# Three stages of a vision tower rebuilt at once: SiLU by table and D*u by matmul in Mamba, softmax sums by a second set of products in top-16 attention, relu attention in five overlapped steps

## The edit

In Mamba ScalarE computes both SiLUs with its own function straight from PSUM, with a load of the function's table before and of the old table after; it also takes the copies that split B and C into bf16 parts. D*u becomes a matmul with a diagonal matrix into the sum over states, and the product with the gate moves from GpSimd to VectorE. In top-16 attention a second set of products with ones gives the softmax sums where they are needed, so that the swap, one of two output products, one copy and the GpSimd product fall away; one product on VectorE comes in. Relu attention is written anew: five images are in flight, scores are also computed turned (keys on partitions), with the row maximum subtracted by matmul, so that nothing is transposed, and the centring and gains of both norms are in the matrices. The classes that only the old form used are gone. The core of the diff, Mamba, top-16 and relu attention (TensorE, ScalarE, VectorE) in this order:

```diff
+                    nc.vector.tensor_scalar(diag[:, h, :], c.ident[:, :], c.col("D", h), None, ALU.mult)
...
-                    yield 10
-                    pool.wait_ge(r["yd"], m + 1)
-                    pool.wait_ge(r["out"], m)
-                    nc.gpsimd.tensor_tensor(yg[:, :, :], yd[:, :, :], sres[:, s], ALU.mult).then_inc(r["yg"], 1)
+                    yield 0
...
-                        pe.wait_ge(r["yd"], m)
+                        pe.wait_ge(r["yg"], m)
                         pe.wait_ge(r["mo"], m)
+                        for h in range(HALF):
+                            nc.tensor.matmul(py[:, h, :], diag[:, h, :], u_[:, s, h, :], start=(h == 0), stop=False)
                     for n_ in range(n0, n0 + n):
                         last = nc.tensor.matmul(py[:, 0:HALF, :], c.ident[:, :], dA[:, :, n_, 1:LT],
-                                                start=(n_ == 0), stop=(n_ == S - 1))
+                                                start=False, stop=(n_ == S - 1))
...
-                    yield 10.2
-                    act.wait_ge(r["e1"], m + 1)
-                    nc.scalar.activation(eu[:, :, :, :], eu[:, :, :, :], ACT.Exp, scale=-1.0).then_inc(r["e"], 1)
-                    yield 10.3
-                    act.wait_ge(r["e"], m + 1)
-                    nc.scalar.activation(eu[:, :, :, :], eu[:, :, :, :], ACT.Ln, bias=c.eps[:, 3:4]).then_inc(r["lne"], 1)
-                    yield 10.4
-                    act.wait_ge(r["lne"], m + 1)
-                    nc.scalar.activation(eu[:, :, :, :], eu[:, :, :, :], ACT.Exp, scale=-1.0).then_inc(r["rec"], 1)
-                    yield 24.1
+                    yield 8.5
+                    nc.scalar.preload_act_table_set(SILU_SET)
+                    act.wait_ge(r["proj"], m + 1)
+                    old(act, r["yg"], m - 1)
+                    for h in range(HALF):
+                        last = nc.scalar.activation(u_[:, s, h, :], pa[:, h, 0:NT], ACT.Silu, bias=c.col("conv_b", h))
+                    last.then_inc(r["u"], 1)
+                    act.wait_ge(r["res"], m + 1)
+                    nc.scalar.activation(sres[:, s], pr[:, :, 0:NT], ACT.Silu).then_inc(r["sres"], 1)
+                    nc.scalar.preload_act_table_set(LN_SETS)
+                    yield 14.0
+                    act.wait_ge(r["bc"], m + 1)
+                    old(act, pbs["rows"], (m - 1) * 2 * NG)
+                    nc.scalar.activation(bc3[:, s, :], pr[0:PARTS * 2 * S, 0, 0:NT], ACT.Copy).then_inc(r["hi"], 1)
...
+                    yield 17
+                    act.wait_ge(r["rest"], m + 1)
+                    nc.scalar.activation(r2[:, :], r1[:, :], ACT.Copy).then_inc(r["mid"], 1)
+                    act.wait_ge(r["mid"], m + 1)
+                    nc.scalar.activation(bc3[2 * S:4 * S, s, :], r2[2 * S:4 * S, :], ACT.Copy).then_inc(r["spread"], 1)
...
-                    yield 10.1
-                    dve.wait_ge(r["proj"], m + 1)
-                    for h in range(HALF):
-                        nc.vector.tensor_scalar(eu[:, 0, h, :], pa[:, h, 0:NT], c.col("conv_b", h), c.LOW, ALU.add, ALU.max)
-                    dve.wait_ge(r["res"], m + 1)
-                    nc.vector.tensor_scalar(eu[:, 1, :, :], pr[:, :, 0:NT], c.LOW, None, ALU.max).then_inc(r["e1"], 1)
-                    yield 17.5
-                    dve.wait_ge(r["rec"], m + 1)
-                    old(dve, r["yd"], m - 1)
-                    old(dve, r["yg"], m - 1)
-                    for h in range(HALF):
-                        last = nc.vector.scalar_tensor_tensor(u_[:, s, h, :], pa[:, h, 0:NT], c.col("conv_b", h), eu[:, 0, h, :], ALU.add, ALU.mult)
-                    last.then_inc(r["u"], 1)
-                    yield 17.6
-                    nc.vector.tensor_tensor(sres[:, s], pr[:, :, 0:NT], eu[:, 1], ALU.mult).then_inc(r["sres"], 1)
-                    yield 24.3
-
-                    dve.wait_ge(r["bc"], m + 1)
+                    yield 16
+                    dve.wait_ge(r["hi"], m + 1)
+                    dve.wait_ge(r["parts"], m)
                     q = 2 * S
-                    nc.vector.tensor_copy(bc3[:, s, :], pr[0:PARTS * q, 0, 0:NT]).then_inc(r["hi"], 1)
-                    yield 26.4
-                    dve.wait_ge(r["hi"], m + 1)
                     nc.vector.tensor_tensor(r1[:, :], pr[0:PARTS * q, 0, 0:NT], bc3[:, s, :], ALU.subtract).then_inc(r["rest"], 1)
-                    yield 25.84
-                    dve.wait_ge(r["rest"], m + 1)
-                    nc.vector.tensor_copy(r2[:, :], r1[:, :]).then_inc(r["mid"], 1)
-                    yield 24.6
-                    dve.wait_ge(r["mid"], m + 1)
-                    nc.vector.tensor_copy(bc3[q:2 * q, s, :], r2[q:2 * q, :])
+                    yield 19.5
+                    dve.wait_ge(r["spread"], m + 1)
                     nc.vector.tensor_tensor(bc3[2 * q:, s, :], r1[2 * q:, :], r2[2 * q:, :], ALU.subtract).then_inc(r["parts"], 1)
...
-                    dve.wait_ge(r["yg"], m)
-                    for h in range(HALF):
-                        last = nc.vector.scalar_tensor_tensor(yd[:, h, :], u_[:, s, h, :], c.col("D", h), py[:, h, :], ALU.mult, ALU.add)
-                    last.then_inc(r["yd"], 1)
+                    dve.wait_ge(r["out"], m)
+                    nc.vector.tensor_tensor(yg[:, :, :], py[:, 0:HALF, :], sres[:, s], ALU.mult).then_inc(r["yg"], 1)
...
-                    yield 8.3
-                    pool.wait_ge(r["rz"], m + 1)
-                    pool.wait_ge(r["xc"], m)
-                    nc.gpsimd.tensor_tensor(at[:, :, :], au[:, :, :], rz[:, :, :], ALU.mult).then_inc(r["at"], 1)
...
-                    pe.wait_ge(r["lnz"], m)
-                    for x in range(2):
-                        for keys, v, n in ((lo, vlo, P), (hi, vhi, KHI)):
-                            for j in range(4):
-                                h = 2 * j + x
-                                last = nc.tensor.matmul(po[32 * j:32 * j + 32, x, 0:NT], v[0:n, s, 32 * h:32 * h + 32],
-                                                        keys[0:n, s, h * NT:(h + 1) * NT], start=(n == P), stop=(n == KHI))
+                    pe.wait_ge(r["at"], m)
+                    for z in range(2):
+                        for x in range(2):
+                            for keys, v, n in ((lo, vlo, P), (hi, vhi, KHI)):
+                                for j in range(4):
+                                    h = 2 * j + x
+                                    w = ones[0:n, x, :] if z else v[0:n, s, x * P + 32 * j:x * P + 32 * j + 32]
+                                    last = nc.tensor.matmul(po[32 * j:32 * j + 32, z, 0:NT], w, keys[0:n, s, h * NT:(h + 1) * NT],
+                                                            start=(x == 0 and n == P), stop=(x == 1 and n == KHI))
                     last.then_inc(r["pv"], 1)
-                    yield 7.2
-                    pe.wait_ge(r["au"], m + 1)
-                    nc.tensor.matmul(po[:, :, 0:NT], sel[:, :], au[:, :, :], start=True, stop=True).then_inc(r["zs"], 1)
                     yield 9.5
                     pe.wait_ge(r["at"], m + 1)
                     pe.wait_ge(r["hs"], m)
-                    for x in range(2):
-                        nc.tensor.matmul(fa[:, 0:NT], wox[:, x, :], at[:, x, :], start=(x == 0), stop=False)
+                    nc.tensor.matmul(fa[:, 0:NT], wo[:, :], at[:, :], start=True, stop=False)
...
-                    nc.scalar.activation(au[:, :, :], po[:, :, 0:NT], ACT.Copy).then_inc(r["au"], 1)
-                    yield 7.6
-                    act.wait_ge(r["zs"], m + 1)
-                    nc.scalar.activation(rz[:, :, :], po[:, :, 0:NT], ACT.Ln).then_inc(r["lnz"], 1)
+                    nc.scalar.activation(rz[:, :], po[:, 1, 0:NT], ACT.Ln).then_inc(r["lnz"], 1)
                     act.wait_ge(r["lnz"], m + 1)
-                    nc.scalar.activation(rz[:, :, :], rz[:, :, :], ACT.Exp, scale=-1.0).then_inc(r["rz"], 1)
+                    nc.scalar.activation(rz[:, :], rz[:, :], ACT.Exp, scale=-1.0).then_inc(r["rz"], 1)
...
+                    yield 8.9
+                    dve.wait_ge(r["rz"], m + 1)
+                    dve.wait_ge(r["xc"], m)
+                    nc.vector.tensor_tensor(at[:, :], po[:, 0, 0:NT], rz[:, :], ALU.mult).then_inc(r["at"], 1)
...
+                    if k == 0:
+                        yield 0.0
+                        pe.wait_ge(r["q"], m)
+                        pe.wait_ge(r["vkept"], m)
+                        nc.tensor.matmul(pp[:, 0:NT], w[:, 0, :], H(m), start=True, stop=True)
+                        nc.tensor.matmul(pv[:, 0:NT], w[:, 1, :], H(m), start=True, stop=True).then_inc(r["qk"], 1)
+                        yield 6.2
+                        pe.wait_ge(r["hc"], m + 1)
+                        pe.wait_ge(r["k"], m + 1)
+                        nc.tensor.matmul(pv[:, NT:NT + P], hc[:, 0:P], w[:, 2, :], start=True, stop=True)
```

(180 more changed lines are left out.)

403 lines of the change are left out of this document (62 added, 341 removed).

## The computation

```python
# Mamba (d_inner 256, 16 states), on layer_norm(x)
xr = x @ in_proj_w
xm, res = jnp.split(xr, 2, axis=-1)
xc = silu(causal_conv4(xm, conv_w) + conv_b)
B, C = jnp.split(xc @ x_proj_w, 2, axis=-1)
delta = jax.nn.softplus(xc @ dt_proj_w + dt_proj_b)
y = selective_scan(xc, delta, A, B, C)      # h = h*exp(d*A) + d*B*u ; y = sum(h*C)
y = (y + xc * Dp) * silu(res)
return y @ out_proj_w

# top-16 attention, 8 heads
_, idx = lax.top_k(logits, 16)
attn = softmax(q . k[idx]); out = attn @ v[idx]
return out @ wo_w.T + wo_b

# relu attention, one head
q = jax.nn.relu(x @ Wq + bq) * SCALE
k = jax.nn.relu(x @ Wk + bk)
v = jax.nn.relu(x @ Wv + bv)
attn = jax.nn.softmax(jnp.einsum('bsd,btd->bst', q, k), axis=-1)
out = jax.nn.relu(jnp.einsum('bst,btd->bsd', attn, v) @ Wo + bo)
h = layernorm(h + layernorm(out) * gamma + beta)
```

## The kernel as it stood

| what | before |
|---|---|
| time, median of three runs | 12321.45 us (12317.96 to 12321.62) |
| profiled execution, its own time | 12312.6 us |
| its span in the trace | 12310.8 us |
| TensorE busy | 8929.6 us (73%) |
| VectorE busy | 7588.9 us (62%) |
| ScalarE busy | 5773.2 us (47%) |
| GpSimd busy | 5359.0 us (44%) |
| mean granted TensorE clock | 0.842 |

### Its profile

The page is one execution under the profiler, slowest core; times in us unless marked ns, Lnnn a source line. Parts: engine busy times, 40 slices in busy tenths (PEclk is TensorE's granted clock), DMA queues, the critical chain, the costliest instruction groups (busy, mean ns, idle before and its releaser), DMA issues. The chain is left out here.

```text
span 12310.8 us, 221019 instructions
## 1 busy us (share of the span) xinstructions
PE 8929.6 (73%) x62287; PEld 6653.3 (54%) x62287; DVE 7588.9 (62%) x19547; ACT 5773.2 (47%) x14503; POOL 5359.0 (44%) x6317
## 2 busy tenths in 40 slices
PE   6566666666666678888887888888878888853673
PEld 3455555555555456666665555555545555752442
DVE  9788888888888834444445777777733333348513
ACT  1455455455445455555565555555533333432421
POOL 3444444444444412222225888888811111110373
PEclk9788888888888889999999999999956666875686
DMA  2000000000000000000000000000000000100133
GB/s 82 6 3 3 3 3 3 3 3 3 3 3 3 3 13 10 10 10 10 10 10 4 0 0 0 0 0 0 0 1 0 0 0 0 44 36 0 31 55 97
DMA packets 122609, 142.67 MB, mean 12 GB/s; under 512 B 17063, under 2 KB 107687, under 8 KB 122407
## 3 DMA queue, kind: packets, MB, share of 16 engines
q1 hardware_dynamic: 89687, 106.23, 2.8%
q0 software_dynamic: 30976, 24.53, 1.4%
q10 hardware_dynamic: 1872, 11.08, 0.2%
HBM read 84.42 MB, written 57.36 MB: 12 GB/s over the span
## 5 line engine op out<-in xcount | busy, mean ns | idle before, releaser
L671 DVE TENSOR_TENSOR_SCAN mam_dB<-mam_dA,mam_dB 128x1360 f32<-128x1360 f32 x512 | 1623.1, 3190 | 29.6 <-DVE mam_dB L660 29.2
L520 PE MATMUL mam_py<-mam_dA,ident 128*128 128x338 f32 x4096 | 1265.1, 453 | 0.0
L590 ACT ACTIVATE mam_dA<-mam_delta,mam_A 128x338 f32<-128x338 f32 x2048 | 1010.4, 569 | 539.6 <-PE mam_py L520 538.3
L437 POOL TENSOR_TENSOR mam_dA<-mam_dB,mam_brow 128x1014 f32<-128x1014 f32 x256 | 552.6, 2159 | 1341.8 <-DVE mam_dB L671 1306.5
L520 PEld LDWEIGHTS mam_py<-mam_dA,ident 128*128 128x128 f32 x4096 | 736.2, 190 | 322.7 <-issue 28.6
L476 PE MATMUL mam_pa<-mam_u_,mam_wdt 128*128 128x169 f32 x1024 | 335.5, 508 | 701.0 <-DVE mam_u_ L628 701.0
L583 ACT ACTIVATE mam_brow<-mam_pb 128x507 f32<-128x507 f32 x512 | 298.9, 584 | 1084.7 <-PE mam_pb L491 1084.7
L1731 ACT ACTIVATE top_ex<-top_psc,top_nm 128x169 f32<-128x169 f32 (+1 forms) x1408 | 494.7, 398 | 664.5 <-POOL top_nm L1606 664.4
L1808 DVE MAX8 top_m<-top_psc 128x8 f32<-128x169 f32 (+1 forms) x1408 | 413.0, 331 | 622.2 <-POOL top_ex L1620 604.7
L1613 POOL TENSOR_SCALAR top_left<-top_left 128x338 f32<-128x338 f32 (+1 forms) x768 | 763.8, 995 | 61.5 <-DVE top_left L1820 1.4
L1647 PE MATMUL top_psc<-top_kk,top_qb 128*128 128x169 f32 (+1 forms) x2816 | 596.0, 332 | 153.0 <-ACT top_ex L1731 151.6
(11 more groups left out here) (487 smaller groups left out, 24674.4 us busy)
## 6 DMA issues: line engine op xcount, KB each, us to landing
tok_xo<-in_xoff SPq DMA_DIRECT2D x64, 196.0 KB, 2.4
moe_table<-gt_rows SPq DMA_DIRECT2D x13, 936.0 KB, 3.7
tok_xb<-in_xbase SPq DMA_DIRECT2D x64, 169.0 KB, 2.3
mamba_out<-mam_mo SPq DMA_DIRECT2D x128, 84.5 KB, 1.8
att_ma<-mamba_out SPq DMA_DIRECT2D x128, 84.5 KB, 1.9
att_mb<-mamba_out SPq DMA_DIRECT2D x128, 84.5 KB, 1.9
moe_acc<-gt_accs SPq DMA_DIRECT2D x13, 832.0 KB, 3.7
ln_x<-moe_acc SPq DMA_DIRECT2D x13, 832.0 KB, 6.4
```

The lines of the kernel that those rows point to most:

```text
L437: nc.gpsimd.tensor_tensor(dA[:, :, n0:n0 + n, 1:LT], dB[:, :, n0:n0 + n, 1:LT], across(brow[:, u, 0:n, :], 1, HALF), ALU.mult).then_inc(ai ...
L520: last = nc.tensor.matmul(py[:, 0:HALF, :], c.ident[:, :], dA[:, :, n_, 1:LT], start=(n_ == 0), stop=(n_ == S - 1))
L590: nc.scalar.activation(dA[:, :, n, 1:LT], delta[:, s], ACT.Exp, scale=A[:, n:n + 1]).then_inc(das["da"], 1)
L671: last = nc.vector.tensor_tensor_scan(flat(dB), flat(dA), flat(dB), 0.0, ALU.mult, ALU.add)
```

## On the chip

New time over old: 0.955, so faster.

The changed kernel takes 11767.45 us (median of three, 11763.97 to 11771.73); the ratio to before is 0.955, interval 0.9535 to 0.9565, so 554 us are won of the 1105 forecast, and the time lies above the forecast range. The profiled execution has a span of 11762.2 us.

What follows compares the result with a forecast made beforehand. It took VectorE to bound Mamba, GpSimd nearly full in top-16, and a chain of waits to set relu attention. Savings of 460 + 145 + 500, about 1105 us, gave 11,215 us, range 10,950 to 11,650.

Steps and rivals of the forecast that it cites:

- Mamba 460 us faster: Mamba: from about 30.5 to 26.9 us an image, 3.6 x 128 = 460 us.
- VectorE sets the pace of Mamba: Mamba: VectorE, 851 of 1000 us busy, about 30.5 us an image with 26 of work, was taken as the limit.
- 3.7 us an image: Mamba: net VectorE work removed, about 3.2 us plus casts of 1.0 us, less one 0.49 us product coming back.
- The table loads are off the path: Mamba: ScalarE, half idle, takes two table loads and copies without lengthening the path.
- the strongest way to a slower kernel: Relu attention stuck at low clock, 280 us more, and Mamba's saving eaten by table loads and waits: 12,600 us; slower 0.04.
- Top-16 attention gives 130 us: Top-16: GpSimd loses a 0.91 us product and a 0.38 us wait; about 1.0 x 128 = 130 us.
- The 15 us: Top-16: some 15 us gained from weight loads ahead of the loop, beside the 130 us.
- Relu attention goes from 11.9 to 8 us by more overlap and a higher clock: Relu attention: five stages shorten the chain and fuller TensorE gets a higher clock; 3.9 x 128 = 500 us.
- 44 records at full clock are 6 us: Relu attention: 44 records an image at top-16's 0.135 us and clock 0.99 are 6 us; by its own 0.32 us, 14.
- of which the forecast named 1.0: Mamba: a 0.5 us VectorE wait ahead of each of the two removed D*u passes.

## Afterwards

### Why the prediction was wrong in size and right in direction

**The outcome and its main cause.** The kernel went from 12321 to 11767 us, ratio 0.955 (0.9535 to 0.9565). Relu attention gave 4.0 us an image, 512 us in all; top-16 attention gave 157 us; the new Mamba stage took 141 us back. With the old Mamba put back into the changed kernel it took 11628 us, so the new Mamba costs 139 us by itself. The forecast was 11,215 us, with Mamba 460 us faster; that one term, wrong by 600 us, is the miss. Mamba lost because its sums over states end 2.64 us later after the scans than before, a good part of that because they start at half the TensorE clock: with TensorE's idle stretch ahead of them filled, and nothing else changed, the kernel took 11562 us, 206 us less.

**The step that failed: "VectorE sets the pace of Mamba".** VectorE was busy 851 of 1000 us there, so the work taken from it, by the forecast 3.7 us an image, was counted almost in full. Only 2.0 us of it showed: VectorE's busy time an image fell from 26.1 to 24.1 us, as its last split of B and C into bf16 parts took 0.9 us more and each of the four scans 0.12 us more than before. And even those 2.0 us did not shorten the period, because the period is a ring through four engines, whose members wait for one another because there is one buffer for the decay factors and their products: VectorE scans, VectorE multiplies by C, TensorE sums over states, ScalarE writes the next image's exponentials where the products were, VectorE scans again. Only work inside the ring counts. Of the work removed, what stood between the scans counted: first scan to last went from 14.53 to 13.22 us. The casts and the D*u pass had stood beside the sums or the exponentials, and taking them away won 0.2 us at most (from the end of the sums to the next scan 7.31 us before, 7.10 after). VectorE's busy time fell to 760 of 1000 us while the period rose by 1.1 us; its longest wait, for the mean matmul queued behind the sums, went from 1.1 to 3.7 us an image, and ScalarE's wait for the sums from 4.2 to 8.8.

**What made Mamba slower: the sums end 2.64 us later after the scans.** Two things, of about the same size in the timeline. The two D*u matmuls were put at the head of the sums, inside the ring: the sums started 3.05 instead of 1.69 us after the scans. And the first six records of the sums took 3.1 us where they had taken 1.9, because they ran at a low clock: the new SiLU on ScalarE lets the products that need u run early, TensorE then idles for 8 us, and the granted clock is 0.50 when it resumes (the lower of its two levels, 1.2 of 2.4 GHz). The changed kernel's own trace shows what that costs, since the clock of these six records differs from image to image: in 121 images the sums start 3.05 us after the scans, and where the clock was 0.50, 0.57 or 0.71 on average they end 12.3, 11.5 or 10.9 us after them (40, 40 and 41 images). Before, those same products had come late, had themselves run at 0.50, and had left the sums a clock of 1.00. With 24 matmuls whose result nobody reads put into the idle stretch, and no other edit, the clock was 1.00 from the first sum and the kernel took 11562 us, 206 us less; these matmuls also shortened the D*u pair, which runs just ahead of the sums, from 1.41 to 0.78 us. VectorE has the same list of work there, and its busy time fell by 0.1 us an image while the period fell by 1.6. So VectorE's amount of work is not what set the period. With the D*u matmuls alone moved into the idle stretch the kernel took 11626 us. With both, and VectorE's last split of B and C moved behind its products, it took 11507 us, 260 us less than the changed kernel, although in two images of three the D*u pair then ran behind the unread matmuls, directly ahead of the sums again. What the moved split gives by itself was not tried; in the changed kernel the sums start 3.05 us after the scans both where it took 0.37 us and where it took 1.57.

The Trainium skill, "TensorE: Matmul & The Clock Gate", section "Loop structure matters more than you think", says that the loop nest decides whether matmuls run at the higher clock; the trace agrees, with 0.50 after an idle stretch of 8 us. The same page of the Trainium skill, section "Part 1: The HAM clock gate", puts the cost of getting up to speed at under 1% of a typical kernel's span; here it is paid anew in every image, filling one idle stretch gave 206 of 11767 us, 1.8%, and the measurement decides.

**"The table loads are off the path": right.** Two loads of 1.28 us an image stand in ScalarE's list while VectorE scans. With relu in place of SiLU and no loads (so not the reference's output) the kernel took 11770.5 us against 11767.5: they cost nothing. The forecast had named them, with a relu attention stuck at the low clock, as the strongest way to a slower kernel; neither happened. (Its 12,600 us for that way left out the gain of top-16 attention.)

**"Top-16 attention gives 130 us": right.** GpSimd was nearly full there, and a 0.91 us product and the 0.38 us wait ahead of it left its list; the period went from 18.2 to 16.95 us, 157 us in all. The sixteen added narrow products, four at a time, did not set the pace, at 86% TensorE busy. The 15 us that the forecast put down to weight loads ahead of that loop was not measured; 26 us lie around the loops of all three stages together.

**"Relu attention goes from 11.9 to 8 us by more overlap and a higher clock": right, and the two can in the main be told apart.** It reached 7.9 us, with TensorE busy 498 of 500 us at clock 1.00. The old stage, with nothing but twelve unread matmuls an image added, had its clock go from 0.61 to 1.00 and its period from 11.9 to 9.8 us: the clock by itself, net of what the added matmuls cost, is worth 2.2 us of the 4.0, 281 us of run time. The new instructions with only three images in flight, as many as the old loop weaves, took 9.4 us, also at 1.00; with five, 7.9 us, so the last two images in flight are worth 1.5 us, and the higher clock came without them. The new instructions by themselves are left with about 0.3 us, and that remainder holds the cost of the added matmuls too, so it is not measured. The forecast's estimate that 44 records at full clock are 6 us, by top-16's mean record, was too low: TensorE was full at 7.9 us, 0.18 us a record.

**The range.** 10,950 to 11,650 us held doubt about the size of each stage's gain, not about the sign of Mamba's. A stage with its busiest engine at 85%, idle for 4.6 us an image, of which the forecast named 1.0, should have been followed round once, from a scan to the next image's scan, before work taken from that engine was counted.

### What to carry to other kernels

Follow one iteration from an instruction to the same instruction of the next one and count only work on that ring; a busy share of 85% does not make an engine the limit. When work is moved earlier, look at what it leaves behind: here that work had run at half clock just ahead of the sums, and once it was gone from there TensorE idled longer and the sums themselves started at half clock. If TensorE's granted clock is low in a stage that waits on it, a few matmuls that nobody reads are a quick way to learn what the clock costs, and how many is worth trying: twelve an image gave 281 us, twenty-four 73.

### What the hardware showed that I had not expected

Added TensorE work made two stages faster, by 206 and 281 us, as the granted clock rose from 0.50 to 1.00 at the start of Mamba's sums and from 0.61 to 1.00 in relu attention.

A small VectorE operation on two SBUF tensors, the last split of B and C, took 0.33 us before and 1.19 us on average after; in the image shown it took 1.56 us:

```profile
2008.57 1.56 DVE L635 TENSOR_TENSOR mam_bc<-mam_r 32x169 bf16<-32x169 f32 x1 [0.16 <-DVE mam_dA L671]
```

The mean mixes two cases, about 1.57 us in 85 of the 128 images and 0.37 us in 42. In each image a GpSimd product was running when the split began, and the split ended 0.19 us after that product did (0.186 to 0.195 us); before, none was running in any image. So the split waited for that product. VectorE's products with C, which read one operand from PSUM, kept their 1.04 us on average beside the same GpSimd work; no run here isolated what makes the difference.

ScalarE's table load took 1283 ns. It began 0.02 us after the exponentials ahead of it ended, and the next function starts 1.30 us after the load began:

```profile
2023.45 4.31 ACT L601 ACTIVATE mam_dA<-mam_delta,mam_A 128x338 f32<-128x338 f32 x9
2027.78 1.28 ACT L552 ACT_TABLE_LOAD   x1
2029.08 0.69 ACT L556 ACTIVATE mam_u_<-mam_pa,cols 128x169 f32<-128x169 f32 x2
```

The Trainium skill, "ScalarE: Activation LUTs", section "What ACT_TABLE_LOAD costs", gives the same 1283 ns and adds 1380 ns of drain to every switch to a different set; no such drain shows here, and the measurement decides.
